# Graph network set-up: 128-column high one-hots, edge loads in 112+15+1 rows, slots gathered before features, slot lists stored from GpSimd's queue

## What was changed

The histogram's high one-hot gets 128 columns, of which 49 are filled and 79 are set to zero once; the high one-hot of the counts gets 128, of which 100 are filled. The edge arrays are loaded in pieces of 112, 15 and 1 rows, the targets ahead of everything else, and the memsets ahead of them cover only the tail's columns. GpSimd gathers the slots before the features. The slot lists are stored from GpSimd's queue and no longer from SyncE's.

```diff
+    WIDE = P - 16
+    SPLIT = next(k for k in range(16, 0, -1) if E % k == 0)
...
-        hot_hi = [pool_a[:, JB * 32 * u:JB * 32 * (u + 1)].bitcast(BF16).rearrange("p (c j) -> p c j", c=64) for u in range(2)]
+        hot_hi = [pool_a[:, JB * 64 * u:JB * 64 * (u + 1)].bitcast(BF16).rearrange("p (c j) -> p c j", c=P) for u in range(2)]
...
-        hots = [(half(space, at, Q * HI).rearrange("p (a d) -> p a d", d=Q),
+        hots = [(half(space, at, Q * P).rearrange("p (a d) -> p a d", d=Q),
...
-            sp.dma_start(src_run[0:E].rearrange("(a b) -> a b", a=625),
-                         t_in["src"].rearrange("(a b) -> a b", a=625)).then_inc(S["src_ld"], 16)
+            def rows_in(tile, name, lo, hi, skip, landed):
+                sp.dma_start(tile[lo:hi, :], t_in[name][skip + lo * EJ:skip + hi * EJ].rearrange("(p j) -> p j", j=EJ)).then_inc(landed, 16)
...
+            sp.wait_ge(S["dst_free"], 1)
+            rows_in(dst_i, "dst", 0, WIDE, 0, S["dst_ld"])
+            rows_in(dst_i, "dst", WIDE, P - 1, 0, S["dst_ld"])
+            last_in(dst_i, "dst", 0, S["dst_ld"])
+            rows_in(dnext, "dst", 0, WIDE, 1, S["next_ld"])
+            rows_in(dnext, "dst", WIDE, P - 1, 1, S["next_ld"])
+            last_in(dnext, "dst", 1, S["next_ld"])
+            sp.dma_start(src_run[0:E].rearrange("(a b) -> a b", a=SPLIT),
+                         t_in["src"].rearrange("(a b) -> a b", a=SPLIT)).then_inc(S["src_ld"], 16)
+            rows_in(src_i, "src", 0, WIDE, 0, S["src_i_ld"])
...
-            sp.dma_start(dst_i[0:P - 1, :], t_in["dst"][0:(P - 1) * EJ].rearrange("(p j) -> p j", j=EJ)).then_inc(S["dst_ld"], 16)
...
             def lists_and_counts():
 
-                sp.wait_ge(S["lists_ready"], 1)
-                with sp.Fori(0, T) as t:
-                    lo = base(sp, t)
-                    with sp.Fori(lo, base(sp, t + 1)) as g:
-                        at = (t * SS + (g - lo) * CH).with_bounds(min_val=0, max_val=SL - CH)
-                        sp.dma_start(slot_ids[bass.ds(g, 1), :, :].rearrange("a p s -> (a p) s"), slot_list[:, bass.ds(at, CH)]).then_inc(S["lists_st"], 16)
...
+            def lists_out():
+
+                pool.wait_ge(S["lists_ready"], 1)
+                with pool.Fori(0, T) as t:
+                    lo = base(pool, t)
+                    with pool.Fori(lo, base(pool, t + 1)) as g:
+                        at = (t * SS + (g - lo) * CH).with_bounds(min_val=0, max_val=SL - CH)
+                        pool.dma_start(slot_ids[bass.ds(g, 1), :, :].rearrange("a p s -> (a p) s"), slot_list[:, bass.ds(at, CH)]).then_inc(S["lists_st"], 16)
...
                 for t in range(T):
                     pool.indirect_dma_start(raw64[:, t, :], None, runs,
                                             bass.IndirectOffsetOnAxis(ap=posn[:, t, 1:2], axis=0)).then_inc(S["raw64_ld"], 16)
+                first_features()
+                lists_out()
...
-            nc.vector.memset(dst_i, -1)
-            nc.vector.memset(src_i, 0)
-            nc.vector.memset(dnext, 1 << 20).then_inc(S["dst_free"], 1)
+            nc.vector.memset(dst_i[:, EL:EJ], -1)
+            nc.vector.memset(src_i[:, EL:EJ], 0)
+            nc.vector.memset(dnext[:, EL - 1:EJ], 1 << 20).then_inc(S["dst_free"], 1)
...
+            for u in range(2):
+                nc.vector.memset(hot_hi[u][:, HN:P, :].rearrange("p c j -> p (c j)"), 0.0)
...
+                for v in range(2):
+                    nc.vector.memset(hots[v][0][:, HI:P, :].rearrange("p a d -> p (a d)"), 0.0)
...
                             ins = nc.vector.tensor_tensor(
-                                hots[v % 2][c], grid2[:, 0:n, :],
+                                hots[v % 2][c][:, 0:n, :], grid2[:, 0:n, :],
...
             with dve.Else():
                 build_counts()
+                features_by_place()
                 sage_by_counts()
...
-                        mm = nc.tensor.matmul(p_hist[0:HN, 0:64], hot_hi[u][:, 0:HN, j], hot_lo[u][:, :, j], start=False, stop=False)
+                        mm = nc.tensor.matmul(p_hist[:, 0:64], hot_hi[u][:, :, j], hot_lo[u][:, :, j], start=False, stop=False)
...
-                            mm = nc.tensor.matmul(psum[4 * (v % 2) + d // DB][0:HI, d % DB * 2 * LO:(d % DB + 1) * 2 * LO],
+                            mm = nc.tensor.matmul(psum[4 * (v % 2) + d // DB][:, d % DB * 2 * LO:(d % DB + 1) * 2 * LO],
                                                   hots[v % 2][0][:, :, d], hots[v % 2][1][:, :, d], start=True, stop=True)
```

More of the change, by code:

```diff
@@ L130, in build @@
         disorder = sb("disorder", [P, 2])
-        hot_hi = [pool_a[:, JB * 32 * u:JB * 32 * (u + 1)].bitcast(BF16).rearrange("p (c j) -> p c j", c=64) for u in range(2)]
-        hot_lo = [pool_a[:, JB * 32 * (2 + u):JB * 32 * (3 + u)].bitcast(BF16).rearrange("p (c j) -> p c j", c=64) for u in range(2)]
+        hot_hi = [pool_a[:, JB * 64 * u:JB * 64 * (u + 1)].bitcast(BF16).rearrange("p (c j) -> p c j", c=P) for u in range(2)]
+        hot_lo = [pool_a[:, JB * 32 * (4 + u):JB * 32 * (5 + u)].bitcast(BF16).rearrange("p (c j) -> p c j", c=64) for u in range(2)]
         keys_bc = pool_a[:, 0:NP]
@@ L234, in build @@
         a_at += PAIRS * P
-        hot_w = Q * (HI + 2 * LO) // 2
-        hots = [(half(space, at, Q * HI).rearrange("p (a d) -> p a d", d=Q),
-                 half(space, at + Q * HI // 2, Q * 2 * LO).rearrange("p (b d) -> p b d", d=Q))
+        hot_w = Q * (P + 2 * LO) // 2
+        hots = [(half(space, at, Q * P).rearrange("p (a d) -> p a d", d=Q),
+                 half(space, at + Q * P // 2, Q * 2 * LO).rearrange("p (b d) -> p b d", d=Q))
                 for space, at in ((free_a, a_at), (pool_a, 0))]
@@ L309, in _, with last_in @@
         def _(sp):
-            sp.dma_start(src_run[0:E].rearrange("(a b) -> a b", a=625),
-                         t_in["src"].rearrange("(a b) -> a b", a=625)).then_inc(S["src_ld"], 16)
-            sp.dma_start(xtab[0:N, :], t_in["x"]).then_inc(S["src_ld"], 16)
-            sp.wait_ge(S["dst_free"], 1)
-            sp.dma_start(dst_i[0:P - 1, :], t_in["dst"][0:(P - 1) * EJ].rearrange("(p j) -> p j", j=EJ)).then_inc(S["dst_ld"], 16)
[L316 to L320, removed]
+            def rows_in(tile, name, lo, hi, skip, landed):
+                sp.dma_start(tile[lo:hi, :], t_in[name][skip + lo * EJ:skip + hi * EJ].rearrange("(p j) -> p j", j=EJ)).then_inc(landed, 16)
+            def last_in(tile, name, skip, landed):
+                sp.dma_start(tile[P - 1:P, 0:EL - skip], t_in[name][skip + (P - 1) * EJ:E].rearrange("(p j) -> p j", p=1)).then_inc(landed, 16)
+            sp.wait_ge(S["dst_free"], 1)
[8 more added lines that the diff above has]
+            rows_in(src_i, "src", 0, WIDE, 0, S["src_i_ld"])
+            rows_in(src_i, "src", WIDE, P - 1, 0, S["src_i_ld"])
+            last_in(src_i, "src", 0, S["src_i_ld"])
+            sp.dma_start(xtab[0:N, :], t_in["x"]).then_inc(S["src_ld"], 16)
             sp.wait_ge(S["const_dve"], 1)
@@ L473, in _, with first_features @@
             pool.wait_ge(S["zero_st"], Z_STORES)
-            for t in range(T):
-                pool.indirect_dma_start(x0[:, t, :], None, xtab,
-                                        bass.IndirectOffsetOnAxis(ap=posn[:, t, 0:1], axis=0)).then_inc(S["xgath"], 16)
+            def first_features():
+                for t in range(T):
+                    pool.indirect_dma_start(x0[:, t, :], None, xtab,
+                                            bass.IndirectOffsetOnAxis(ap=posn[:, t, 0:1], axis=0)).then_inc(S["xgath"], 16)
             pool.wait_ge(S["meta_ready"], 1)
@@ L585, in _ @@
             nc.vector.tensor_copy(nodekey[:, :], nodekey_i[:, :])
-            dve.wait_ge(S["dst_ld"], 32)
-            dve.wait_ge(S["next_ld"], 32)
+            dve.wait_ge(S["dst_ld"], 48)
+            dve.wait_ge(S["next_ld"], 48)
             nc.vector.memset(disorder[:, 1:2], 1.0)
@@ L819, in place_edges @@
                     wait_count(dve, S["s_stored"], 16 * j + 16)
-            dve.wait_ge(S["src_i_ld"], 32)
+            dve.wait_ge(S["src_i_ld"], 48)
             with dve.If(disordered(dve) > 0):
@@ L824, in _, with features_by_place @@
             dve.drain()
-            dve.wait_ge(S["xgath"], 16 * T)
-            nc.vector.tensor_copy(xp.rearrange("p t d -> p (t d)"), x0[:, :, :].rearrange("p t d -> p (t d)"))
+            def features_by_place():
+                dve.wait_ge(S["xgath"], 16 * T)
+                nc.vector.tensor_copy(xp.rearrange("p t d -> p (t d)"), x0[:, :, :].rearrange("p t d -> p (t d)"))
+                dve.drain()
             total = chunk_total(dve)
-            dve.drain()
             with dve.If(base(dve, 1) > SC):
+                features_by_place()
                 mask_by_chunk()
@@ L1267, in _ @@
             pe.wait_ge(S["const_dve"], 2)
-            zb = zeros[:, 0:32].bitcast(BF16)
+            zw, zb = zeros[:, 0:64].bitcast(BF16), zeros[:, 0:32].bitcast(BF16)
```

(6 more changed lines are left out.)

## What the kernel has to compute

```python
edge_index = stack([src, dst])            # 103125 edges (2 x 50000 and 3125 loops), sorted by dst
x = layernorm(x + sage(x))                # 3125 nodes, 64 features
x = layernorm(x + transformer(x))
# sage, 3 layers: agg = segment_sum(h[src], dst) / max(degree, 1)
#                 h = agg @ Wl + h @ Wr + b          (relu but for the last)
# transformer: h = gelu(x @ Wi.T + bi); 4 layers, 8 heads, width 128:
#   q[dst], k[src], v[src]; softmax over the edges of each dst; gated skip,
#   layer norm, feed-forward of 512; then @ Wo.T + bo
```

## The kernel as it stood

| | |
|---|---|
| median of 3 runs | 6228.71 us (6228.08 to 6236.82) |
| profiled execution | 6216.4 us, its span 6214.5 us |
| PE, DVE, POOL busy over the span | 52%, 51%, 58% |
| granted TensorE clock, mean; in the first 900 us | 0.705; 1.00 |
| histogram, L1275, 806 matmuls | 49.4 to 139.5 us |
| slot list stores, L418, 116 issues | 355 to 512 us |
| in 600 to 700 us (counting): PE, DVE, ACT busy | 100.0, 53.3, 36.9 us |
| in 400 to 500 us: PE, DVE, ACT, POOL busy | 0, 0, 0, 0 |

### Profiler output for the unedited kernel

One profiled execution on the slowest core, in us unless ns is written; L12 is line 12 of the kernel. 1 busy time (PEld: TensorE's weight loads), 2 busy tenths in 40 slices (PEclk: granted clock), 3 DMA queues, 4 the chain that ended last, 5 costly groups with the idle time before them and its releaser, 6 DMA issues.

```text
span 6214.5 us, 87889 instructions
## 1 busy us (share of the span) xinstructions
PE 3244.8 (52%) x16088; PEld 2762.3 (44%) x16089; DVE 3172.3 (51%) x5715; ACT 1212.4 (20%) x2564; POOL 3616.3 (58%) x3778
## 2 busy tenths in 40 slices
PE   5016967744455456444555573445555634455555
PEld 5016967424344444343544452444444433444443
DVE  4523533225566565355566643556666345665563
ACT  0002300111122222111222231112222211122222
POOL 0310011047777776577777756777777477777773
PEclk9999999656666676555666765656667666676676
DMA  1002255134444443344444424444444244444431
GB/s 54 6 8 56 76 185 202 53 70 108 108 109 106 107 107 85 80 108 107 109 106 107 107 74 93 108 107 109 106 107 106 64 104 109 107 107 108 106 104 28
DMA packets 290838, 592.20 MB, mean 95 GB/s; under 512 B 150028, under 2 KB 152490, under 8 KB 282711
## 3 DMA queue, kind: packets, MB, share of 16 engines
q0 software_dynamic: 178608, 493.68, 31.1%
q1 hardware_dynamic: 112062, 97.08, 5.3%
HBM read 552.21 MB, written 39.48 MB: 95 GB/s over the span
## 4 chain that ended last, share of the span: by engine, by line
POOL 36%; issue 26%; PE 14%; DMA 7%; DVE 6%; POOLq 4%; DVEq 3%; SPq 2%; ACT 1%; ACTq 0%
POOL pool_a L514 20%; POOL pool_a L519 15%; PE psum L1316 4%; DMA pool_a<-kvtab,ids 3%; POOLq L299 2%; DMA ids<-slot_ids 2%; PE psum L1386 2%; PE psum L1385 2%; PE psum L1336 2%; PE psum L1275 1%; DVE pool_a L639 1%; POOLq L517 1%; PE psum L1422 1%; SPq L418 1%; DVE score L899 1%
## 5 line engine op out<-in xcount | busy, mean ns | idle before, releaser
L1422 PE MATMUL psum<-wv,ident 128*128 x8352 | 1816.7, 403 | 2190.7 <-DVE wv L918 2178.3
L1422 PEld LDWEIGHTS psum<-wv,ident 128*128 128x128 f32 x8352 | 1706.0, 301 | 2348.3 <-issue 2348.0
L514 POOL DMA_INDIRECT pool_a<-kvtab,ids x1856 | 1789.0, 964 | 627.2 <-issue 595.6
L519 POOL DMA_INDIRECT pool_a<-kvtab,ids x1664 | 1579.6, 949 | 506.9 <-issue 502.3
L893 DVE TENSOR_TENSOR prod<-pool_a,psum 128x1024 f32<-128x1024 f32 x464 | 566.1, 1220 | 1313.2 <-SPq L379 1204.6
L1169 ACT ACT_TABLE_LOAD x384 | 492.7, 1283 | 1965.1 <-DVE delta L903 1868.6
L913 DVE TENSOR_TENSOR wv<-pool_a,psum 128x1088 f32 x464 | 597.2, 1287 | 169.9 <-issue 169.9
L899 DVE TENSOR_REDUCE score<-prod 128x1088 f32 x464 | 597.4, 1287 | 103.9 <-issue 103.9
L532 POOL DMA_INDIRECT xtab<-pool_b,posn x50 | 47.9, 959 | 625.7 <-DVEq L699 619.8
L532 POOL DMA_INDIRECT kvtab<-pool_b,posn x100 | 102.2, 1022 | 467.7 <-ACTq L1137 429.9
L1169 ACT ACTIVATE expo<-delta x464 | 121.9, 263 | 761.9 <-DVE delta L903 757.6
(11 more groups left out here) (206 smaller groups left out, 3302.6 us busy)
## 6 DMA issues: line engine op xcount, KB each, us to landing
pool_a<-kvtab,ids POOLq DMA_INDIRECT x3520
arena<-counts SPq DMA_DIRECT2D x60, 800.0 KB
counts<-pool_b SPq DMA_DIRECT2D x52, 400.0 KB
pool_a<-counts SPq DMA_DIRECT2D x15, 800.0 KB
ids<-slot_ids SPq DMA_DIRECT2D x464, 4.0 KB, 2.3
pool_a<-xtab SPq DMA_DIRECT2D x3, 800.0 KB
slot_ids<-pool_b SPq DMA_DIRECT2D x116, 4.0 KB, 1.4
pool_a<-natural SPq DMA_DIRECT2D x1, 1600.0 KB, 6.3
```

The costliest lines, as they stand in the source:

```text
L514: pool.indirect_dma_start(rows[:, u, s, :], None, table, bass.IndirectOffsetOnAxis(ap=ids[:, u, s:s + 1], axis=0)).then_inc(rows_ld[u], 16)
L519: pool.indirect_dma_start(rows[:, u, s, :], None, table, bass.IndirectOffsetOnAxis(ap=ids[:, u, s:s + 1], axis=0)).then_inc(rows_ld[u], 16)
L1422: mm = nc.tensor.matmul(p_acc[:, 0:HEADS * VW], ident[:, :], wv[:, bass.ds(g % 2, 1), s, :], start=(s == 0), stop=(s == CH))
```

## Expected

Only the chain ahead of the aggregation, the first 800 of 6214 us, was taken to change, one engine or queue binding at a time: -25 (loading) -30 (histogram) -205 (lists, including gathers) = -260, so 5968 us, range 5885 to 6055.

## Measured

The edit saved 4.0% of the run time.

| | before | after |
|---|---|---|
| median | 6232.76 us (4 runs, 6228.08 to 6241.34) | 5981.06 us (4 runs, 5977.14 to 5989.75) |
| ratio | | 0.9597, 95% interval 0.9580 to 0.9613 |
| span of the profiled execution | 6214.5 us | 5987.7 us |
| first histogram matmul | 49.4 us | 17.9 us |
| slots landed, lists ready | 345.9, 354.6 us | 294.1, 302.8 us |

The kernel is 251.7 us faster by the medians. The aggregation starts 255.7 us earlier. The profiled executions differ by only 226.8 us, since what the change leaves alone took 28.9 us longer in the second one (last row). Over the eight traces of this study it took 5419 to 5455 us, in no order that goes with an edit; why it varies is open.

What follows compares the result with a forecast made beforehand.

Steps and rivals of the forecast that it cites:

- the stop: Counts: counting stood still 158 us while SyncE issued 116 list stores before the first count store, at 513 us.
- Loading: Load of the targets ahead of the histogram: 27.25 us on the chain become 6 to 8 us, about -25 us.
- Histogram: Histogram matmuls: full-width weights load much faster, so DVE and no longer PE becomes the limit, -30 us.
- Width of the counts: Counting matmuls: 5.4 us a block falls to about 3.6, so 52 blocks take some 190 us, not 283.
- List stores on GpSimd: 116 list stores take 250 us from near 343, end near 590 and bind the aggregation's start: -205 us, gathers' 30 included.
- The two side cases: Whole kernel: near 5900 us if the lists hide fully, near 6040 us if DVE's hot-building slows GpSimd.
- Gathers: Before the counts: the features' 25 gathers go behind the slots' 25, so counts can start 30 us earlier.
- The rival: 128 columns load no faster (+75 and +55 us), GpSimd stores take over 4 us each: near 6280 us; slower given 0.02.

## Looking back

### Why the forecast held, and which of its steps failed

**Main cause of the outcome: the count stores no longer queue behind the list stores.** Before, the lists were ready at 354.6 us, and SyncE issued 116 stores of 4 KB before the first store of counts at 513.3 us. Counting has two output buffers and two sets of PSUM banks, so it stopped after four of its 52 blocks, and all engines stood idle. With only these stores moved back to SyncE's queue, the same dead stretch returned (0.00 us busy on all engines between 350 and 450 us), the aggregation started 130.4 us later, and the kernel was 137 us slower by the ratios to the kernel before. The forecast had this step right. It called the stop 158 us, which is the time from the lists ready to the first count store; PE itself stood still for some 125 us, since it finished those four blocks (128 matmuls, up to 395 us) and went on at 520.1.

**The start of the aggregation moved by 255.7 us, and four parts make up nearly all of it.** Each was undone alone: list stores 130.4 us, wide one-hots 75.4, loading in pieces 26.9, slots before features 22.3. They add up to 255.0. That this is so close to 255.7 is in part chance: the order of the loads and the smaller memsets, worth another 4.1 us, are in none of the four, so the parts overlap by some 3 us. By the ratios of the total times the four come to 137, 73, 12 and 6 us, 228 in all. For the two small ones these totals are not distinct from nothing, and no run shows whether all of their gain reaches the end. The measured difference of the medians is 251.7 us, against 260 forecast. But the forecast's sum was right in part by luck: two errors of about 30 us cancelled, one in the histogram and one in the stretch from the lists to the aggregation.

**Loading, forecast -25 us: right, a little small.** With 127 rows in one piece the chain waits 27.2 us for the targets, in the kernel before and in the changed kernel with that piece put back. The first histogram matmul came 31.5 us earlier with the whole change, of which 27.4 are the pieces and 4.1 the smaller memsets and the order of the loads. While the 127-row pieces ran, the trace shows a steady 26 GB/s at a DMA share of 0.06, which is one engine of the 16; with pieces of 112 and 15 rows it shows 214 GB/s at a share of 0.71 between 2 and 4 us. The Trainium skill, DMA: Bandwidth & Descriptors, in the section on why a DMA increments its semaphore by 16, says that a transfer of 127 partitions gets one DMA engine and one of 128 or 96 gets sixteen; the trace agrees for 127.

**Histogram, forecast -30 us: wrong, it was +2.4.** The forecast took the aggregation's 96 ns a matmul (128 weight columns, 192 moving ones) as a sign that 128 weight columns load fast in the histogram too, which has only 64 moving ones, and made DVE the limit. The 806 matmuls took 92.49 us, 114.8 ns each, against 111.7 ns with 49 columns, and DVE still waited for PE. What the forecast overlooked is how the moving columns are read. The aggregation reads them one after the other (its weights have a step of 32 elements, as those of the counts); the histogram and the counts read every 31st or 32nd element of a buffer. In the counts this was tested: with the moving operand alone read from consecutive addresses, a matmul took 67 ns and not 123, and that at the lower clock; with the weights alone read so, 112.5 ns. That the same holds in the histogram was not run; it is argued from the equal shape and the nearly equal pitch, and the histogram differs in one more thing, since all its matmuls add into the same 64 columns of PSUM. The Trainium skill, SBUF — State Buffer, under Specifications (TRN2), has 16-byte lines in SBUF and a penalty for each access that goes to a new one; the run with consecutive moving columns agrees.

**Width of the counts, forecast from 5.4 to 3.6 us a block: right in kind, 3.9 us measured.** With narrow matmuls in the otherwise changed kernel the counts took 283.1 us, with wide ones 204.5: 170 ns against 123 for a load of 128 columns in place of 100. The forecast had 190 us, paced by DVE and by the stores. PE was still the limit, for the reason above. The Trainium skill, TensorE: Matmul & The Clock Gate, under Weight-path perf modes, says that weights of 128 columns in a type other than fp32 load in a faster way; the counts agree. In the histogram, going from 49 to 128 columns gained nothing (111.7 to 114.8 ns).

**List stores on GpSimd, forecast to end near 590 us on the old clock and to hold up the aggregation: wrong.** The forecast charged 0.95 us of descriptor work, the time of an indirect gather, and 1.2 us of loop to each. They were 0.54 us busy with 0.5 us between two of one tile, 1.4 us each over all, and the last one started at 503.5 us, before the last count. So the step from lists ready to aggregation gained 203.9 us (433.5 to 229.6), some 29 more than the 175 that the forecast gave it, which paid for most of the histogram's 32. The forecast also took the old start of the aggregation as near 800 us, where the trace has 788.1. The lists were close, though: with the moving columns of the counts read from consecutive addresses, the last count store went out at 486 us, and the lists held the aggregation until 511.

**The two side cases.** For lists that hide fully the forecast gave some 5900 us. They did hide, and the time was 5981, for the most part because the histogram gained nothing and the counts took 204.5 us and not 190; the slots also came 7 us less early than forecast, and the old start was 788 and not 800. For a GpSimd slowed by DVE it gave 6040 us. GpSimd was slower in one place: its 25 feature gathers, now in the same stretch as DVE's work on the lists, took a mean of 1.50 us each, where they took 0.95 before. That put off the first list store but cost nothing, as the lists still ended first; whether DVE is the cause was not tested.

**Gathers, forecast -30 us: 22 to 23.** The 25 slot gathers no longer stand behind those of the features, but they have to wait for the chunk totals: GpSimd had the positions at 252.4 us and began at 261.2. Before, the feature gathers had hidden that wait.

**The rival, 128 columns loading no faster and each GpSimd store taking over 4 us, 6280 us.** In the histogram 128 columns were indeed no faster, but the price was 2.4 us and not the rival's 75; in the counts they were faster, and the stores took 1.4 us.

### What to carry to other kernels

Small stores that nobody waits for soon should not be issued in the same queue ahead of those that free a buffer: 116 issues of 4 KB cost 130 us here, in a stretch where the trace shows no engine busy. Before a matmul's pitch is taken from another one, compare not only columns but also the step at which each operand is read; the step of the moving operand was worth at least 56 ns of 123 in the counts. Where the unchanged rest of a long kernel varies by 15 to 30 us, the size of a small set-up change is read from the time at which the next stage starts, not from the total.

### What was not expected of the hardware

Matmuls of 128 weight columns and 64 moving ones took 123 ns at a granted clock of 1.00 with both operands read at a step of 32 bf16 elements, 112.5 ns with consecutive weights, and 67 ns at a granted clock of 0.50 with consecutive moving columns. With 100 weight columns and both operands at that step, the pitch was 170 ns at a granted clock of 1.00 (the kernel before) and 170 ns at 0.50 (the changed kernel with narrow matmuls): in that loop the lower clock cost nothing. A memset of 2449 bf16 elements took 2.1 us on DVE, twice as long as an operation on 1519 elements with two operands (0.98 us), so the added zero columns put 4.2 us of DVE work ahead of the first key operation.
